# The logarithm between reconstruction and its reciprocal kept in PSUM instead of SBUF

**Profile.** The page is one execution under the profiler, slowest core; times in us unless marked ns, Lnnn a source line. Parts: engine busy times, 40 slices in busy tenths (PEclk is TensorE's granted clock), DMA queues, the critical chain, the costliest instruction groups (busy, mean ns, idle before and its releaser), DMA issues.

```text
span 202.5 us, 12941 instructions; the slowest of 8 cores (201.1 to 202.5 us)
## 1 busy us (share of the span) xinstructions
PE 188.9 (93%) x5910; PEld 160.9 (79%) x5910; DVE 146.7 (72%) x612; ACT 104.5 (52%) x360; POOL 11.1 (6%) x23
## 2 busy tenths in 40 slices
PE   8999999898899999999999999999999999999994
PEld 6748579667788888988888889888888898888773
DVE  2699878776877777787777777877777778777521
ACT  2686673342455545445555454455554544555291
POOL 5350700000000000000000000000000000000000
PEclk9999999999999999999999999999999999999999
DMA  2791000000000000000000000000000000000001
GB/s 74 141 274 28 5 0 2 3 3 3 3 3 2 0 0 0 0 0 0 3 0 0 0 0 0 0 2 0 0 0 0 0 2 0 2 0 0 6 0 39
DMA packets 1489, 3.01 MB, mean 15 GB/s; under 512 B 288, under 2 KB 800, under 8 KB 1472
## 3 DMA queue, kind: packets, MB, share of 16 engines
q1 hardware_dynamic: 1360, 2.69, 5.3%
q10 hardware_dynamic: 112, 0.11, 0.2%
HBM read 2.60 MB, written 0.20 MB: 14 GB/s over the span
## 4 chain that ended last, share of the span: by engine, by line
PE 75%; ACT 13%; DVE 8%; issue 3%; DVEq 0%
PE image L1080 25%; PE image L1061 20%; PE sums L1095 9%; ACT ry L496 4%; ACT ry L494 4%; PE image L900 3%; DVE hf L836 3%; ACT sums L502 3%; PE image L1110 3%; ACT sums L500 1%; PE image L1254 1%; PE image L946 1%; PE image L1249 1%; PE image L1032 1%; PE image L938 1%
## 5 line engine op out<-in xcount | busy, mean ns | idle before, releaser
L1061 PE MATMUL image<-hf,band 64*64 64x64 f32 x2352 | 60.9, 221 | 7.8 <-DVE hf L836 7.2
L1061 PEld LDWEIGHTS image<-hf,band 64*64 64x64 f32 x2352 | 52.0, 134 | 13.2 <-DVE hf L836 10.5
L1080 PE MATMUL image<-nf,band 64*64 64x64 f32 x2400 | 57.7, 221 | 0.8 <-DVE s L790 0.8
L1080 PEld LDWEIGHTS image<-nf,band 64*64 64x64 f32 x2400 | 52.1, 134 | 2.6 <-DVE s L790 0.9
L494 ACT ACTIVATE ry<-image 128x162 f32<-128x162 f32 (+1 forms) x96 | 26.2, 273 | 40.4 <-PE image L1061 39.0
L810 DVE SCALAR_TENSOR_TENSOR rt<-image,ry 128x162 f32<-128x162 f32 (+1 forms) x96 | 27.0, 282 | 21.4 <-ACT ry L496 18.9
L1095 PE MATMUL sums<-hf,con 128*64 128x64 f32 x600 | 33.0, 234 | 0.3 <-DVE hf L829 0.2
L496 ACT ACTIVATE ry<-ry 128x162 f32<-128x162 f32 (+1 forms) x96 | 29.3, 305 | 3.0
L836 DVE SCALAR_TENSOR_TENSOR hf<-sums,hf 128x128 f32<-128x128 f32 (+1 forms) x100 | 25.3, 254 | 6.1 <-ACT sums L502 5.5
L829 DVE SCALAR_TENSOR_TENSOR hf<-image,hf 128x128 f32<-128x128 f32 (+1 forms) x100 | 25.3, 254 | 5.7 <-PE image L1080 5.7
L1095 PEld LDWEIGHTS sums<-hf,con 128*64 128x64 f32 x600 | 23.6, 136 | 7.0 <-DVE hf L829 0.6
(11 more groups left out here) (185 smaller groups left out, 159.5 us busy)
## 6 DMA issues: line engine op xcount, KB each, us to landing
band<-in_band SPq DMA_DIRECT2D x1, 768.0 KB, 10.0
con<-in_con SPq DMA_DIRECT2D x1, 504.0 KB, 6.0
w<-in_w SPq DMA_DIRECT2D x1, 336.0 KB, 11.3
w<-in_w SPq DMA_DIRECT2D x1, 288.0 KB, 10.6
xw<-in_xw SPq DMA_DIRECT2D x1, 192.0 KB, 3.2
x<-in_x SPq DMA_DIRECT2D x1, 192.0 KB, 11.4
out<-out_t SPq DMA_DIRECT2D x2, 96.0 KB, 1.7
wqkv<-in_wqkv ACTq DMA_DIRECT2D x1, 108.0 KB, 3.4
```

Source lines behind the costliest of these rows:

```text
L1061: mm = nc.tensor.matmul(outer(out, dy, dx), band[rows, 1, c, n], square(hf[rows, j, c]), start=(n == 0), stop=(n == len(NEAR) - 1), skip_g ...
L1080: mm = nc.tensor.matmul(square(out), band[rows, 0, q, n], outer(nf[rows, j, q], dy, dx), start=(n == 0), stop=(n == len(NEAR) - 1), skip_g ...
```

**Starting point.**

- time, median of 3 runs: 204.24 us (204.20 to 204.59)
- span of the profiled execution, slowest core: 202.5 us (8 cores: 201.1 to 202.5)
- granted TensorE clock: 1.000 on seven cores, 0.999 on one
- TensorE busy (matmul): 188.9 us, 93%
- VectorE busy: 146.7 us, 72%
- ScalarE busy: 104.5 us, 52%
- share of the chain that ended last: PE 75%, ACT 13%, DVE 8%
- TensorE's idle time before L1061: 7.8 us, of it 7.2 us ended by the normalisation (L836)

**Reference program.**

```python
def step(h, _):
    recon = conv2d(h, wt, HEADS)
    nu = x / jnp.maximum(recon, EPS)
    h = h * conv2d(nu, wp, HEADS)
    h = h / jnp.maximum(h.sum(axis=1, keepdims=True), EPS)
    return (h, None)
h, _ = lax.scan(step, h, None, length=ITERS)   # ITERS = 25, EPS = 1e-6
```

**Modification.** The logarithm of the seed is written to columns 128 to 208 of the PSUM bank whose columns 0 to 80 it reads, and the exponential reads it there; the exponential still writes to the SBUF tile `ry`. The waits and the order are unchanged.

```diff
+LOGS = 128
...
+        def logs_of(j, chunks):
+            return image[j][:, chunks, LOGS:LOGS + OCOL]
...
                 act.wait_ge(S["rec_" + tag], i)
-                nc.scalar.activation(ry[:, j, chunks], recon_of(j, chunks), ACT.Ln, bias=TINY).then_inc(S["ln_" + tag], 1)
+                nc.scalar.activation(logs_of(j, chunks), recon_of(j, chunks), ACT.Ln, bias=TINY).then_inc(S["ln_" + tag], 1)
                 act.wait_ge(S["ln_" + tag], i)
-                nc.scalar.activation(ry[:, j, chunks], ry[:, j, chunks], ACT.Exp, scale=-1.0).then_inc(S["y_" + tag], 1)
+                nc.scalar.activation(ry[:, j, chunks], logs_of(j, chunks), ACT.Exp, scale=-1.0).then_inc(S["y_" + tag], 1)
```

**Outcome.** Run time went down by 1.0%.

The kernel with the change took 202.07 us (median of 4 runs, 201.97 to 202.39), the kernel before 204.22 us in the same comparison: a ratio of 0.9898, 95% interval 0.9885 to 0.9911, so 1.8 to 2.3 us faster. That is outside the predicted range, which ended at 202.8 us, and 2.3 times the predicted gain of 0.95 us.

What follows compares the result with a forecast made beforehand. TensorE was taken to set the time, idle once an iteration behind image 0's seed. Of 48 ns saved (32 plus 16), 40 ns in each of 24 iterations gave 0.95 us, hence 203.3 us, range 202.8 to 204.1 us.

Steps and rivals of the forecast that it cites:

- The costs of the instructions: In ScalarE's seed of 162 columns: exponential from PSUM 32 ns less, logarithm to PSUM about 16 ns less, together 48 ns.
- The visible wait: TensorE's 0.30 us idle before image 1's reconstruction, delayed by image 0's seed: gain 16 to 48 ns an iteration, 40 taken.
- the other three seeds of an iteration run while TensorE is busy: All seeds except image 0's of 162 columns: claimed off the path that sets the end, with no gain counted.
- The feared way to the other side: ScalarE waiting for the PSUM bank shared with VectorE and TensorE: 40 ns a seed, 1.0 us, 205.2 us; slower: chance 0.07.

**Why the prediction was wrong.**

A seed is ScalarE's logarithm and exponential that make the first reciprocal of a reconstruction; an iteration has four, for each image one of 162 columns (part four) and one of 81 (part two). The main cause of the measured outcome: both seeds of 162 columns held TensorE up, each at a place of its own, and each became 49 ns shorter (exponential 339 to 307 ns, logarithm 307 to 290 ns). TensorE's iteration fell from 5.779 to 5.686 us, 47 ns before image 1's reconstruction and 46 ns inside image 0's factor sums, and 93 ns in each of 24 iterations make 2.2 us, where 2.15 us were measured (204.22 to 202.07 us). The prediction was 203.3 us, in a range of 202.8 to 204.1 us. With the logarithm in PSUM for image 0's part four alone, the kernel took 202.93 us, for image 1's part four alone 202.85 us, against 204.19 us before; with both parts two alone it took 204.35 us, no difference.

- **The costs of the instructions: right.** The prediction took 32 ns off the exponential from two rows of one shape and estimated 16 ns for the logarithm; 32 and 17 were measured. The 32 ns compared an exponential from SBUF with a logarithm from PSUM, as if the function made no difference; the exponential from PSUM then took the same 307 ns as that logarithm. Giving the logarithm a tile of its own in SBUF left the exponential at 339 ns and the kernel at 204.49 us, ratio 1.0005 (0.9972 to 1.0038), so the place of the source is what counts. The Trainium skill, in "Perfetto Trace Analysis", section "Optimizing Scalar/DVE Operations", puts ScalarE's access overhead at about 93 ns on SBUF and 51 ns on PSUM, as time for which the engine is busy. The trace agrees for the source: the next instruction that needs nothing of the exponential started 245 ns behind its start with the source in SBUF and 201 ns with it in PSUM, 44 ns less, where the page's two figures differ by 42 ns; the exponential's own row became only 32 ns shorter. The Trainium skill, in "ScalarE: Activation LUTs", section "Step-by-step: what each stage is for", calls PSUM the faster destination for ScalarE; the 17 ns agree.
- **The visible wait: right in kind, its term a little small.** The prediction said that image 0's seed of 162 columns delays ScalarE's work on the sums of image 1, and so TensorE. It counted 40 of its 48 ns, because the next instruction starts inside the exponential anyway and the shorter read might show only in part. TensorE's gap there became 47 ns shorter. The next instruction, the logarithm of the sums, started 60 ns sooner: 16 ns from the seed's own logarithm, and 44 ns because it followed the exponential's start by 201 instead of 245 ns. It then took 13 ns more itself, so nearly the whole saving of the seed arrived. The 7 ns that the term was too small make 0.2 us in 24 iterations.
- **The failed step: "the other three seeds of an iteration run while TensorE is busy".** So the prediction put what they are worth at nothing. For the two seeds of 81 columns that held: 47 ns less in each left the kernel at 204.35 us against 204.19 us. For image 1's seed of 162 columns it did not. TensorE was busy by its rows and yet held up. VectorE's fixed order put the seed ratio of image 1 (its first reciprocal times x) ahead of an update that four of image 0's twelve factor-sum matmuls needed, and the seed ratio started 0.03 us after the exponential's end. The gap between two matmuls there was 184 ns, where image 1's sums have 52 ns; it became 138 ns, which is half of the kernel's gain: 46 ns in 24 iterations make 1.1 us that the prediction had at nothing. The place could use no more of the 49 ns: the seed ratio then followed the instruction ahead of it by 208 instead of 243 ns, the distance that VectorE also keeps behind such an instruction where it waits for nothing. Putting only the update ahead of the seed ratio, with ScalarE as before, gave 137 ns at that gap, although the kernel then took 208.72 us, since a later ratio made TensorE wait elsewhere.
- **Why the profile did not list it, and where it could be read.** A factor-sum matmul's row is 234 ns long on average, longer than the gap of 184 ns, so the rows overlap and the wait is booked as busy time: that of the factor sums fell from 33.0 to 31.9 us, and their idle time stayed at 0.3 us. Before the change it showed in two equal pieces of work of different length: twelve factor-sum matmuls took 0.75 us for image 0 and 0.57 us for image 1. The Trainium skill, in "Perfetto Trace Analysis", section "Identifying the Most-Contended Engine", says that matmul busy time is no good measure of how close TensorE is to its limit, because matmuls are pipelined; this trace agrees: with the same 5910 matmuls the busy time fell by 1.3 us, from 188.9 to 187.6 us.
- **The feared way to the other side did not come.** The prediction gave ScalarE a possible wait of 40 ns a seed for a bank that TensorE and VectorE use too. The logarithm and the exponential showed no lengthening, with means of 290 and 307 ns over 48 of each. That says nothing of two engines in one bank at once: in this kernel VectorE reads a part's bank only behind the exponential, and TensorE writes it only behind VectorE. The 13 ns of the logarithm of the sums are the one lengthening found, and their cause stays open.

**What to carry to other kernels.**

When an operation of a side engine becomes shorter, follow each of its instances in an iteration to what stands behind it on every engine in fixed order, not only the instance before a listed idle time. Read TensorE's waits from the starts of its matmuls, or compare two pieces of equal work, since a gap shorter than a matmul's row is hidden in busy time. The instances that nothing waits for, here the two of 81 columns, can be left as they are. Before moving an instruction forward in a fixed order, price what it pushes back: here moving VectorE's update ahead of the seed ratio saved 47 ns at its gap and lengthened the iteration by 191 ns.

**What the runs showed of the hardware.**

ScalarE's cost by place, for the same instruction: an exponential from PSUM instead of SBUF is 32 ns shorter at 162 columns (339 to 307) and 33 ns at 81 (272 to 239); a logarithm written to PSUM instead of SBUF is 17 ns shorter at 162 (307 to 290) and 15 ns at 81 (238 to 223). At twice the columns each saving is the same within 2 ns, so in these runs both belong to the instruction and not to its columns. The logarithm of the sums that starts while such an exponential runs started 44 ns sooner behind its start (245 to 201 ns) and took 13 ns more (207 to 220 ns). With the logarithm in PSUM for image 0's seed of 162 columns alone it was as long (219 ns), for image 1's alone it stayed at 207 ns, so it comes with the exponential ahead of it; why was not tried.

VectorE followed an update of 128 columns with its next instruction 208 ns later when it waited for nothing, although the update's own row is 0.29 us long.
